# 32x32 transposes on the vector engine, with pairs of bf16 values handled as 32-bit elements

## The chip, the cores and the metric

The kernel runs on one core of one Trainium2 chip. The metric is device time in microseconds (us), median of three runs. A time "of the trace" comes from one further execution recorded by the hardware profiler. The engines are named as the profile names them: PE is TensorE (PEld its weight loads), DVE is VectorE, ACT is ScalarE, POOL is GpSimd, SP issues DMAs.

## The reference, cut to what matters

```python
e = stack([tbl_f[ids[:, f]] for f in range(39)], axis=1)     # 512 samples x 39 fields x 16, float32

x0 = h = e
outs = []
for W in (W0, W1):                                             # W0: 128 x (39*39), W1: 128 x (39*128)
    h = einsum('bfd,bqd,hfq->bhd', x0, h, W)
    outs.append(h)
z = sum(concatenate(outs, axis=1), axis=2)                     # 512 x 256

h = relu(concatenate([z, dense_ctx], axis=1) @ W_top1 + b_top1)   # 272 -> 512
h = relu(h @ W_top2 + b_top2)                                     # 512 -> 256
y = h @ W_top3                                                    # 512 x 1
```

## The kernel before, in words

The 512 samples are worked through in 16 blocks of 32 samples (`BLOCKS`), four blocks to a chunk. Every engine has its own instruction stream, written out by hand in loops, and the streams meet only in counting semaphores. A wait at the head of an instruction also holds everything behind it on the same engine, so the order of the source is the order of the work.

**From a gathered row to `stack`.** For block n, POOL gathers 8 rows for each partition into `emb` (L316; 128 gathers in all, four quarters of the partitions holding eight fields each). The float32 values are split into three bf16 parts whose sum is the value: ACT copies the first (`take_first`), DVE subtracts it (`take_rest`, L402), ACT copies the second (`take_second`), DVE subtracts again and writes the third (`take_third`, L407). All three land in `parts`, 128 partitions x 32 columns x 16 values; seven more fields come into it by three small DMAs of SP (`place_hot`, L289). In `parts` the 32 partitions of a quarter are the samples and the 32 columns are fields and parts. The routine `stack_parts` (L410) turns this round: with one DVE instruction, L416, it transposes every 32x32 square of (partition, column), once for each of the 16 values of the embedding, and writes `stack`, where partitions are fields and columns are samples. The views handed to it are rearranged to "p d c" and "p d b", so the 32 elements of a square lie 32 bytes apart, in what is read and in what is written. There is one such instruction a block, 16 in all.

**Who reads `stack`.** PE multiplies it with 0/1 matrices: `place_middle` (L767), `place_outer` (L789, three matmuls to `outer_ps`, two of them in half 0 and one in half 1) and `place_rows` (L775). ACT copies two of the results to `kept`, and DVE multiplies them (`multiply`, L431 and L433), which gives the pairwise products of the first layer; ACT and DVE split each product in a high and a low part (`take_hi`, L531, and `take_lo`, L442), and PE multiplies the parts with the weights of the layer (`layer_hi` L800 and L801, `layer_lo` L807, `layer_squares` L814).

**The step.** Step n of the main loop finishes block n and prepares block n+1 and the stack of block n+2. On DVE its order is: `multiply(n, 1)`, `take_lo(n, 1)`, `multiply(n+1, 0)`, `split_squares`, `take_lo(n+1, 0)`, `take_rest(n+2)`, `spread_rows(n+1)` (L460, `diag`), `take_third(n+2)`, `stack_parts(n+2)`, and in steps 1 to 3 four or five `one_hot` comparisons (L351) behind it; in step 0 three of them stand ahead of the stack of block 1. On PE its order is: `place_outer(n, 1)`, a share of the second layer (`z2`, L857) or of the MLP, `turn(n-1)` (L823), `place_outer(n+1, 0)`, which needs stack n+1, `layer_hi(n, 0)`, `layer_lo(n, 0)`, `place_middle(n+1)`, two groups of `sum_over_d(n-1)` (L832) with `layer_hi(n, 1)`, `layer_lo(n, 1)` and another share of `z2` between them, `place_rows(n+1)` and `layer_squares(n)`. Step 1 also makes stack 2, so stacks 2 and 3 both come from it. In steps 8 and 12 the MLP of a chunk takes the place of a share of `z2` (`top1`, `top2` L883, `top3` L892). Steps 14 and 15 make no stack, and behind step 15 come the last chunk's second layer (L985) and MLP.

Of the kernel before, what the change touches and what calls it, by code (L numbers as in the profile page):

```python
# [8 lines left out]
F32 = mybir.dt.float32  # L9
# [42 lines left out]
CHUNK_BLOCKS = 4  # L52
# [23 lines left out]
def dlrm_cin_tower(nc, hot_tiles, table, id_first, id_rest, hot_table, hot_ids, hot_bounds, hot_iota,  # L76
                   select, place, ident, masks, w0_ab, w0_ba, w1, wtop1, wtop1_dense, b1, wtop2, b2, wtop3, dense, out):
    with ExitStack() as ctx:
        def sb(name, shape, dt):
            return ctx.enter_context(nc.sbuf_tensor(name, shape, dt))  # L80
# [47 lines left out]
        parts = [sb(f"parts{i}", [P, 32, D], BF16) for i in range(CHUNK_BLOCKS)]  # L128
        rest = sb("rest", [P, PER_QUAD, D], F32)
        stack = [sb(f"stack{i}", [P, BLOCK, D], BF16) for i in range(2)]  # L130
# [197 lines left out]
        def _(dve):  # L328
# [81 lines left out]
            def stack_parts(n, k, first):  # L410

                dve.wait_ge(third_part, n + 1)
                dve.wait_ge(hot_placed[k % CHUNK_BLOCKS], HOT_DMAS * (n // CHUNK_BLOCKS + 1))
                if not first:
                    dve.wait_ge(outer_done, 2 * (n - 1))
                nc.vector.transpose(stack[k % 2][:].rearrange("p b d -> p d b"),  # L416
                                    parts[k % CHUNK_BLOCKS][:].rearrange("p c d -> p d c")) \
                    .then_inc(stack_ready, 1)

            def multiply(n, k, h, first):  # L420
# [41 lines left out]
            def split(n, k, first):  # L462
                take_rest(n, k, first)
                take_third(n, k)
                stack_parts(n, k, n < 2)

            def early_step(n):

                take_lo(n, 1, n == 0)
                split_squares(n)  # L470
                for c, u in MADE[n]:
                    one_hot_columns(c, u)
                take_rest(n + 1, n + 1, False)
                take_third(n + 1, n + 1)
                stack_parts(n + 1, n + 1, True)
                multiply(n + 1, n + 1, 0, False)
                take_lo(n + 1, 0, False)
                spread_rows(n + 1, n + 1)

            def step(n, k, more=2):  # L480

                first = n == EARLY
                multiply(n, k, 1, False)
                if first:
                    take_rest(n + 1, k + 1, False)
                if first:
                    take_third(n + 1, k + 1)
                    stack_parts(n + 1, k + 1, False)
                take_lo(n, 1, False)
                if more:  # L490
                    multiply(n + 1, k + 1, 0, False)
                split_squares(n)
                if more:
                    take_lo(n + 1, 0, False)
                if more > 1:
                    take_rest(n + 2, k + 2, False)
                if more:
                    spread_rows(n + 1, k + 1)
                if more > 1:
                    take_third(n + 2, k + 2)  # L500
                    stack_parts(n + 2, k + 2, False)
                for c, u in MADE.get(n, ()):
                    one_hot_columns(c, u)
# [683 lines left out]
```

## Time and profile before

| what | us |
|---|---|
| median of 3 runs | 271.35 (271.27 to 271.68) |
| the profiled execution's own time | 270.64 |
| its span, first to last instruction | 268.8 |
| mean granted TensorE clock | 0.917 of full |
| DVE busy | 208.9 (78%) |
| PE busy | 203.2 (76%) |
| ACT busy | 154.7 (58%) |
| POOL busy | 139.5 (52%) |

The shares are averages over a start of about 53 us with large transfers, a long row of alike steps, and a tail that has no stack to make. The chain of waits is the view that tells which instruction released which; a busy engine that nobody waits for costs nothing.

### The profile page before, as it was taken

To read this page: it belongs to the slowest core of one execution; us is meant where nothing else is said; L and a number is where in the kernel's file an instruction comes from. 1 tells how busy PE (TensorE), PEld (TensorE's weight loads), DVE (VectorE), ACT (ScalarE), POOL (GpSimd) and SP (SyncE) were. 2 spreads that over 40 slices of the span, in tenths; PEclk is the share of its full clock that TensorE was granted. 3 is DMA by queue.
4 is the path that set the end of the run, shared out by engine and by line. 5 is a ranking of instruction groups with operands and counts; after the bars stand their busy time and mean duration, and the time that the engine had idled before them with its cause. 6 is when DMAs were issued, how large, how long until landed. Compare 5 with 4: busy or idle time off the path is not lost.

```text
span 268.8 us, 4110 instructions
## 1 busy us (share of the span) xinstructions
PE 203.2 (76%) x1456; PEld 156.2 (58%) x1472; DVE 208.9 (78%) x265; ACT 154.7 (58%) x314; POOL 139.5 (52%) x132
## 2 busy tenths in 40 slices
PE   0542851574948678797978889897979897999996
PEld 0131530442635446585857667766767676788894
DVE  3796995799999997989898879898986998870100
ACT  2501715565573836676767677775768676873303
POOL 3877777778777888777777787671000000000000
PEclk9965895596797959999999999999999999999999
DMA  7631780100000000000000000000000000000000
GB/s 226 187 77 18 228 326 9 13 9 11 8 6 6 7 10 8 10 7 12 7 9 6 12 6 9 7 11 2 5 0 0 0 2 0 2 0 1 2 0 3
DMA packets 10985, 8.49 MB, mean 32 GB/s; under 512 B 6547, under 2 KB 10003, under 8 KB 10836
## 3 DMA queue, kind: packets, MB, share of 16 engines
q1 hardware_dynamic: 6148, 5.70, 6.8%
q0 software_dynamic: 4096, 1.06, 4.4%
q10 hardware_dynamic: 720, 1.46, 1.7%
q8 instruction: 12, 0.20, 0.3%
q14 instruction: 9, 0.07, 0.1%
HBM read 7.85 MB, written 0.01 MB: 29 GB/s over the span
## 4 chain that ended last, share of the span: by engine, by line
PE 48%; DVE 21%; issue 8%; ACT 5%; DVEq 0%; ACTq 0%
DVE stack L416 11%; PE h_ps L800 8%; PE sums_ps L832 8%; PE h_ps L807 7%; PE h_ps L801 7%; PE h_ps L985 3%; PE top_ps L857 3%; PE outer_ps L789 3%; ACT products_hi L531 3%; DVE one_hot L351 3%; PE top_ps L883 2%; DVE diag L460 2%; DVE parts L407 2%; DVE rest L402 1%; DVE products L431 1%
## 5 line engine op out<-in xcount | busy, mean ns | idle before, releaser
L316 POOL DMA_INDIRECT emb<-table,rows_sb x128 | 139.3, 1089 | 42.7 <-issue 38.4
L442 DVE TENSOR_TENSOR products_lo<-products,products_hi 128x1024 fp32r<-128x1024 f32 x64 | 59.5, 957 | 18.2 <-ACT products_hi L531 18.2
L531 ACT ACTIVATE products_hi<-products 128x1024 fp32r<-128x1024 f32 x64 | 51.8, 839 | 34.2 <-DVE products L431 33.1
L800 PE MATMUL h_ps<-products_hi,w_hi 128*128 128x512 f32 x96 | 45.1, 470 | 1.7 <-ACT products_hi L531 1.5
L431 DVE TENSOR_TENSOR products<-outer_ps,kept 128x1024 f32<-128x1024 f32 x32 | 40.9, 1277 | 6.4 <-ACT kept L531 4.7
L789 PE MATMUL outer_ps<-stack,select_sb 128*128 128x512 bf16 x34 | 12.9, 468 | 36.4 <-DVE stack L416 28.9
L801 PE MATMUL h_ps<-products_hi,w_lo 128*128 128x512 f32 x96 | 40.1, 418 | 0.0
L416 DVE STREAM_TRANSPOSE stack<-parts 128x512 bf16<-128x512 bf16 x16 | 38.2, 2388 | 0.7 <-DVE parts L407 0.2
L531 ACT ACTIVATE sums<-sums_ps 128x320 f32<-128x320 f32 x61 | 26.7, 437 | 15.0 <-PE sums_ps L832 13.9
L857 PE MATMUL top_ps<-sums,w_sb 128*128 128x128 f32 x234 | 31.5, 279 | 4.3 <-ACT hot_sb L531 2.7
L857 PEld LDWEIGHTS top_ps<-sums,w_sb 128*128 128x128 f32 x234 | 29.4, 191 | 4.9 <-issue 4.0
L807 PE MATMUL h_ps<-products_lo,w_hi 128*128 128x512 f32 x96 | 28.9, 410 | 0.5 <-DVE products_lo L442 0.4
L800 PEld LDWEIGHTS h_ps<-products_hi,w_hi 128*128 128x128 f32 x96 | 19.8, 206 | 10.2 <-issue 4.2
L832 PE MATMUL sums_ps<-diag,h1t 64*128 64x160 f32 x248 | 25.2, 322 | 0.0
L789 PEld LDWEIGHTS outer_ps<-stack,select_sb 128*128 128x128 bf16 x48 | 3.7, 102 | 32.9 <-DVE stack L416 22.6
L807 PEld LDWEIGHTS h_ps<-products_lo,w_hi 128*128 128x128 f32 x96 | 18.6, 197 | 5.7 <-DVE products_lo L442 1.4
L801 PEld LDWEIGHTS h_ps<-products_hi,w_lo 128*128 128x128 f32 x96 | 19.6, 204 | 3.8
L832 PEld LDWEIGHTS sums_ps<-diag,h1t 64*128 64x128 f32 x248 | 17.8, 186 | 6.2 <-issue 4.9
L531 ACT ACTIVATE kept<-outer_ps 128x512 f32<-128x512 f32 x32 | 18.8, 586 | 3.8 <-PE outer_ps L789 2.5
L351 DVE TENSOR_TENSOR one_hot<-hot_all,hot_rows_of_tile 128x1024 bf16<-128x1024 int16 (+1 forms) x28 | 18.6, 727 | 0.2 <-DMA hot_all<-rows_dram 0.2
L823 PE MATMUL turn_ps<-ident_sb,h_sb 128*128 128x128 f32 x64 | 10.7, 294 | 6.8 <-ACT h_sb L531 6.8
L531 ACT ACTIVATE h1t<-turn_ps 128x512 f32<-128x512 f32 x16 | 9.6, 598 | 6.7 <-PE turn_ps L823 6.7
(103 smaller groups left out, 263.5 us busy)
## 6 DMA issues: line engine op xcount, KB each, us to landing
w_sb<-w SPq DMA_DIRECT2D x1, 2496.0 KB, 11.2
emb<-table,rows_sb POOLq DMA_INDIRECT x128, 2.3
wtop_sb<-wtop SPq DMA_DIRECT2D x2, 512.0 KB, 4.0
parts<-hot_sb SPq DMA_DIRECT2D x48, 7.0 KB
hot_all<-rows_dram SPq DMA_DIRECT2D x1, 672.0 KB, 7.3
sums<-hot_table ACTq DMA_DIRECT2D x1, 464.0 KB, 3.9
sums<-w_ab ACTq DMA_DIRECT2D x1, 448.0 KB, 4.5
sums<-w_ba ACTq DMA_DIRECT2D x1, 448.0 KB, 5.5
```

The lines of the kernel that those rows point to most:

```text
L316: nc.gpsimd.indirect_dma_start(emb[k][:, j, :], None, table, bass.IndirectOffsetOnAxis(ap=rows_sb[:, n, j:j + 1], axis=0),).then_inc(gathe ...
L351: nc.vector.tensor_tensor(one_hot[t % RING][:, 0:tiles, :], samples.broadcast_to([P, tiles, CHUNK]), hot_rows_of_tile[:, 0:tiles, :], ALU. ...
L416: nc.vector.transpose(stack[k % 2][:].rearrange("p b d -> p d b"), parts[k % CHUNK_BLOCKS][:].rearrange("p c d -> p d c")) \
L431: nc.vector.tensor_tensor(products[h][:, PIECES[0], :], second.broadcast_to([P, 2, COLS]), others[:, 0:2, :], ALU.mult).then_inc(product_r ...
L442: nc.vector.tensor_tensor(products_lo[h][:, tiles, :], products[h][:, tiles, :], products_hi[h][:, tiles, :].bitcast(F32), ALU.subtract).t ...
L531: return nc.scalar.activation(out_, in_, ACT.Copy)
L789: last = nc.tensor.matmul(outer_ps[:, a, :], select_sb[:, 1 + a, :], s, start=True, stop=True)
L800: nc.tensor.matmul(h1_ps[:], w0_hi[:, w, :], hi, start=(w == 0), stop=False)
L801: nc.tensor.matmul(h1_ps[:], w0_lo[:, w, :], hi, start=False, stop=False)
L807: last = nc.tensor.matmul(h1_ps[:], w0_hi[:, PER_HALF * h + t, :], products_lo[h][:, t, :], start=False, stop=False)
L832: last = nc.tensor.matmul(out_[r][:, g * PER_TILE * SLOTS:(g + 1) * PER_TILE * SLOTS], h1t[rows, 2 * phase + g, :], diag[k % 2][rows, :, c ...
L857: last = nc.tensor.matmul(top_ps[:, 0:CHUNK], w1_sb[:, f, :], sums[:, c % 2, f, :], start=(f == 0), stop=(f == FIELDS - 1))
```

## The change

One instruction is changed, L416 of `stack_parts` (L417 in the new numbering). Both views are read as float32 ahead of the rearrangement, so two neighbouring bf16 values of the embedding (2d and 2d+1) are one 32-bit element. Each instruction then covers 8 squares of 32x32 in place of 16: a partition streams 256 elements of 4 bytes in place of 512 of 2 bytes. The bytes that are read and written, their places and the spacing of 32 bytes are the same.

```diff
@@ stack_parts
                 if not first:
                     dve.wait_ge(outer_done, 2 * (n - 1))
-                nc.vector.transpose(stack[k % 2][:].rearrange("p b d -> p d b"),
-                                    parts[k % CHUNK_BLOCKS][:].rearrange("p c d -> p d c")) \
+
+                nc.vector.transpose(stack[k % 2][:].bitcast(F32).rearrange("p b d -> p d b"),
+                                    parts[k % CHUNK_BLOCKS][:].bitcast(F32).rearrange("p c d -> p d c")) \
                     .then_inc(stack_ready, 1)
```

No instruction is moved, added or removed on any engine, and all waits are the same; the 16 transposes alone differ, in their shape.

## Rows read from the trace of the kernel before

**Rows 1.** The page's engines; the chain of waits, its shares of the span by line.
```profile
PE 203.2 (76%) x1456; PEld 156.2 (58%) x1472; DVE 208.9 (78%) x265; ACT 154.7 (58%) x314; POOL 139.5 (52%) x132
...
by line: DVE stack L416 10.8%; PE h_ps L800 8.0%; PE sums_ps L832 7.9%; issue 7.6%; PE h_ps L807 7.0%; PE h_ps L801 7.0%; PE h_ps L985 3.3%; PE top_ps L857 3.0%; PE outer_ps L789 2.9%; ACT products_hi L531 2.8%; DVE one_hot L351 2.5%; PE to
```
**Rows 2.** Groups by line and shape: xcount | busy us, mean ns | idle before.
```profile
L416 DVE STREAM_TRANSPOSE stack<-parts 128x512 bf16<-128x512 bf16 x16 | 38.2, 2388 | 0.7 <-DVE parts L407 0.2
L442 DVE TENSOR_TENSOR products_lo<-products,products_hi 128x1024 fp32r<-128x1024 f32 x32 | 39.3, 1227 | 10.8 <-ACT products_hi L531 10.8
...
L351 DVE TENSOR_TENSOR one_hot<-hot_all,hot_rows_of_tile 128x1024 bf16<-128x1024 int16 x24 | 15.6, 708 | 0.2 <-DMA hot_all<-rows_dram 0.2
...
L433 DVE TENSOR_TENSOR products<-kept 128x512 f32<-128x512 f32 x16 | 10.9, 682 | 0.0
...
L402 DVE TENSOR_TENSOR rest<-emb,parts 128x128 f32<-128x128 f32 x16 | 4.6, 286 | 0.0
```
**Rows 3.** Chain of waits, one steady step: start us, us, what.
```profile
172.91 2.40 DVE stack L416
...
182.87 0.63 ACT products_hi L531
...
185.06 0.29 DVE parts L407
...
185.38 2.40 DVE stack L416
```
**Rows 4.** Timeline of that step: start, length, instruction, [idle before].
```profile
174.95 1.40 DVE L431 TENSOR_TENSOR products<-outer_ps,kept 128x1024 f32<-128x1024 f32 x1
175.35 0.61 PE L789 MATMUL outer_ps<-stack,select_sb 128*128 128x512 bf16 x2 [1.67 <-DVE stack L416]
```
**Rows 5.** Timeline, PE waiting for stacks 2, 3 and 5.
```profile
55.80 0.61 PE L789 MATMUL outer_ps<-stack,select_sb 128*128 128x512 bf16 x2 [1.61 <-DVE stack L416]
65.73 1.04 PE L789 MATMUL outer_ps<-stack,select_sb 128*128 128x512 bf16 x2 [1.42 <-DVE stack L416]
...
95.73 1.03 PE L789 MATMUL outer_ps<-stack,select_sb 128*128 128x512 bf16 x2 [1.88 <-DVE stack L416]
```
**Rows 6.** Timeline, PE waiting for stacks 0 and 1.
```profile
25.45 1.48 PE L789 MATMUL outer_ps<-stack,select_sb 128*128 128x512 bf16 x3 [6.90 <-DVE stack L416]
41.63 1.06 PE L789 MATMUL outer_ps<-stack,select_sb 128*128 128x512 bf16 x2 [3.39 <-DVE stack L416]
```
**Rows 7.** Timeline, PE around stacks 6 and 10.
```profile
111.53 0.11 PEld L789 LDWEIGHTS outer_ps<-stack,select_sb 128*128 128x128 bf16 x2 [0.36 <-DVE stack L416]
162.88 0.11 PEld L789 LDWEIGHTS outer_ps<-stack,select_sb 128*128 128x128 bf16 x2 [0.35 <-DVE stack L416]
```
**Rows 8.** Stack 3: its timeline row, and the chain of waits behind it, over DVE.
```profile
63.28 2.39 DVE L416 STREAM_TRANSPOSE stack<-parts 128x512 bf16<-128x512 bf16 x1
...
63.70 1.62 issue
65.32 3.32 DVE one_hot L351 x5
```
**Rows 9.** Stretches: length, busy of PE, PEld, DVE, ACT, POOL, granted clock, DMA.
```profile
95.70:100.60 4.90, 4.87 (x12) 3.25 (x12) 4.37 (x7) 1.32 (x2) 4.25 (x3) 0.50 0.06 9
...
224.25:268.80 44.55, 40.24 (x306) 34.52 (x306) 16.19 (x18) 19.90 (x45) 0.00 (x0) 1.00 0.01 1
```
**Rows 10.** Timeline, two gathers of POOL in a steady step.
```profile
173.46 0.95 POOL L316 DMA_INDIRECT emb<-table,rows_sb  x1 [0.30 <-issue]
174.72 0.94 POOL L316 DMA_INDIRECT emb<-table,rows_sb  x1 [0.30 <-issue]
```
**Rows 11.** Weights: issue in the timeline, size and landing; PE's first wait in step 1.
```profile
29.97 0.43 SPq L301 DMA_DIRECT2D w_sb<-w  x1
...
w_sb<-w SPq DMA_DIRECT2D x1, 2496.0 KB, 11.2
...
49.95 0.59 PE L789 MATMUL outer_ps<-stack,select_sb 128*128 128x512 bf16 x1 [7.10 <-DVE dense_hl L519]
```

## Prediction

> **What bounds the kernel now.** I read the page first. No engine is full: DVE is busy 78% of the span, PE 76% [rows 1]. So the busy shares don't tell the bound, and the chain of waits must. It gives the largest single share to the changed instruction, L416, with 10.8% of 268.8 us, which is 29.0 us or twelve executions of 2.39 us [rows 1, 2]. The chain through one steady step shows why [rows 3]: stack (2.40 us, stack 11), then PE's `place_outer` that reads it, PE's layer and sums behind that, ACT's high part at 182.87, DVE's third part at 185.06, and the next stack at 185.38. It is one closed loop of 12.47 us (185.38 - 172.91), and the transpose is a link of it. Behind stacks 3 and 4 it closes over DVE instead: the chain goes from the stack's time on DVE (there mostly written as issue, 1.62 us) to the `one_hot` comparisons that stand next on DVE [rows 8]. The transpose is a link there as well.
>
> The second thing to read is the slack beside it: how much earlier the stack may come before something else ends last. That is PE's idle time right before L789. It is 1.67 us in the steady step [rows 4]. The same wait stands for stacks 7, 8, 9, 11, 12, 13 and 15, within 0.02 us (one row for seven). For stacks 2 to 5 it is 1.61, 1.42, 1.87 and 1.88 us [rows 5] (one row for the last two); for stacks 0 and 1 it is 6.90 and 3.39 us [rows 6]. For stacks 6, 10 and 14 it is only 0.36, 0.35 and 0.35 us [rows 7] (one row for the last two): there PE comes late itself, once because of `hot_sb`, twice because of the MLP.
>
> **The change, cost by cost.** Nothing moves, so there are two questions: how long the new transpose takes, and how much of the difference reaches the end.
>
> The old one takes 2388 ns for 512 elements of 2 bytes in each partition [rows 2]. Other DVE work gives the part that doesn't grow with the elements. The 4-byte rows of 128, 512 and 1024 elements take 286, 682 and 1227 ns, so an element costs (1227 - 682) / 512 = 1.06 ns and an instruction some 0.145 us (682 - 512 x 1.06 = 139; 286 - 136 = 150) [rows 2]. The transpose thus streams for 2388 - 145 = 2243 ns, 4.38 ns an element, four times the plain price, or 140 ns a square. No row here shows a transpose of 4-byte elements, so the new cost has to be bounded.
>
> - If the price is by element or by square, 256 elements in 8 squares cost 2243 / 2 + 145 = 1267 ns. The saving is 1.12 us.
> - The low end: if what makes the element four times as dear belongs to 2-byte elements alone, the new one streams at the plain rate of 4-byte rows, 256 x 1.06 + 145 = 416 ns. The saving is 1.97 us.
> - If the price is by byte, nothing changes: 2388 ns. Rows of this engine do show such a price: 1024 elements of 2 bytes take 708 ns and 1024 of 4 bytes 1227 ns [rows 2], an element being 1.93 times as dear at double width ((1227-145)/(708-145) = 1.92).
> - The high end: if a 4-byte element is four times as dear as a 2-byte one (its two halves each taken through the squares in a pass of their own, with every pass paying double), it costs 256 x 4 x 4.38 + 145 = 4630 ns, a loss of 2.24 us. That is further up than the 1.92 of any row; I keep it for the far end.
>
> I take 1.27 us. The plain price by byte in the rows belongs to operations that run near one element a nanosecond or faster; the transpose stands four times above that, so width is not what limits it. What it has in place of that is a number of elements, far apart, and a number of squares, and both are halved.
>
> The Trainium skill has a rule that says otherwise for both sizes ("Vector Engine (DVE) Microarchitecture Reference", section 3.8, the reshape front-end): the array for 32x32 transposes is pipelined to sustain one element a cycle and lane. The trace disagrees for the 2-byte form: the plain rows show about that rate, 1.06 ns an element, by which 512 would stream in 0.54 us, and the instruction took 2.39 us [rows 2]. If the rule came true for the 4-byte form, the time would be that of the rival "plain rate" below. Against this stands the skill's page "Advanced Engine Details and Errata", section on SBUF cachelines: each access that falls in another 16-byte line pays a penalty. By it the spacing of 32 bytes, which stays, would keep every one of the 256 accesses dear, and the sum would be the one taken here. No row here separates the two.
>
> **What reaches the end.** A saving at stack k shortens the loop by the smaller of 1.12 us and the slack at that place:
>
> - stacks 0 and 1, slack 6.90 and 3.39: 2 x 1.12. In this opening everything behind the stack hangs on it. The 2.5 MB of weights, issued at 29.97 us, land 11.2 us later, near 41.2 us, and PE passes its waits for weights and dense split only at 49.95 us, so moving that part up by 2.24 us does not run into the transfer [rows 11].
> - stacks 2 to 5, slack at least 1.42: 4 x 1.12. Behind stacks 3 and 4 it is DVE's own row of work that is shortened (stack, `one_hot`, `multiply`), and its first follower starts 2.04 us behind the stack's start (63.28 to 65.32) [rows 8], so the price there is DVE's time and is halved like the rest.
> - stacks 7, 8, 9, 11, 12, 13, 15, slack 1.67: 7 x 1.12. Beside PE, DVE's `multiply` is also right behind the stack (174.95 for a stack that started at 172.91), and moves with it [rows 4]. What is late next is PE: of a steady step of 12.47 us it would have 0.55 us of waiting left (1.67 - 1.12).
> - stacks 6, 10, 14, slack 0.36, 0.35, 0.35: 1.06 together. DVE comes 1.12 us earlier there and then waits.
>
> Sum: 13 x 1.12 + 1.06 = 14.56 + 1.06 = 15.6 us. The tail behind the last stack's start, 44.55 us with PE busy for 40.24 [rows 9], keeps its length but for that stack. POOL stays out of it: its gathers in a steady step start 1.26 us apart [rows 10], so eight to a block are 10.1 us. The shortened steady step is 11.35 us, and the gathers run up to four blocks ahead, so POOL would not be late.
>
> Against the profiled execution's own time: 270.64 - 15.6 = 255.0 us. The median of the runs shown lies 0.71 us above that execution (271.35), so the forecast is 255.7 us.
>
> A small term I leave out of the sum and in the range: in the stretch behind stack 5, 95.70 to 100.60, PE was granted half its clock (0.50), the lower of its two levels, after idling, while the tail, like the steady steps, has 1.00 [rows 9]. If the shorter wait kept it up, that step would gain up to about 0.75 us more.
>
> **The rivals.**
>
> - *Plain rate.* The 4-byte form streams as the other 4-byte rows do, in 0.42 us; saving 1.97 us. Then PE's slack ends last nearly everywhere: 2 x 1.97 + (1.61 + 1.42 + 1.87 + 1.88) + 7 x 1.67 + 1.06 = 3.94 + 6.78 + 11.69 + 1.06 = 23.5 us, which gives 271.35 - 23.5 = 247.9 us. For it: four times the plain rate in the old form is odd. Against it: the elements stay 32 bytes apart. Chance 0.14.
> - *In between.* An element of double width costs more than one of single width but less than two, 1.5 to 2.2 us for the instruction; savings of 0.19 to 0.89 us. Over 13 stacks, with 0.19 x 3 or the slacks of 1.06 at the others, that is 3.0 to 12.6 us: 258.7 to 268.3 us. Chance 0.12.
> - *By byte.* The instruction keeps its 2.39 us; the rows for width in [rows 2] speak for it, the distance from the plain rate against it. 271.35 us. It is also the case in which the change doesn't do what it says. Chance 0.06.
> - *Slower: the double pass.* The 4-byte form is dearer than two 2-byte ones. It decides from the point where an element costs over 8.76 ns. In this direction there is no slack that could take it up, so all 16 count, stacks 6, 10 and 14 too: at 4630 ns the loss is 16 x 2.24 = 35.8 us, 307.2 us; a form only a tenth dearer in streaming costs 16 x 0.22 = 3.6 us, 274.9 us. For it: nothing in the trace excludes it, no 4-byte transpose being there. Against it: no row has an element over 1.92 times as dear at double width. Chance 0.08.
>
> **How the numbers follow.** The likeliest case, price by element or square, has 0.60; its own range is 253.5 to 258 us (transpose between 1.15 and 1.4 us, the clock's 0.75 us on top). The range that is to hold 8 in 10 reaches down to the plain rate with a little of the clock's gain, 247.0 us, and up through most of the in-between case, 267.0 us. What it leaves out is the by-byte case, the slower one and the top of the in-between, together under 0.2. No change means within 0.2%, about 0.5 us, which is what a measurement of this kernel can tell. Faster: 0.60 + 0.14 + 0.12 = 0.86. Same: 0.06. Slower: 0.08.
>
> **What would show it.** In the changed kernel's profile the group of L417 should read 128x256 with a mean near 1270 ns; PE's wait before L789 should be near 0.55 us in the steady step, and none at stacks 6, 10 and 14; the steady step should be near 11.35 us. The chain should still name the stack in steady steps, with half its share. The tail should keep its length. A mean near 420 ns with no PE wait left at all would show the plain rate; a mean of 2.39 us the price by byte. The forecast is wrong if the mean is right and the steady step is not shortened by as much, which would mean a second loop with under 1.12 us of slack that I have not seen, with ACT or POOL named before the next stack.

## The result, and the profile after

The changed kernel takes 248.88 us (median of 4, 246.41 to 249.69) where the kernel before took 271.38 us on the same chip: ratio 0.9154, 95% interval [0.9084, 0.9224], 22.5 us faster. Forecast were 255.7 us in a range of 247.0 to 267.0. The time lies in the range, but near the "plain rate" rival (247.9 us) and outside the likeliest case's own range (253.5 to 258). Six further executions gave a median of 249.08 us (ratio 0.9177 [0.9143, 0.9211]).

The page of the changed kernel: engines, shares of the chain by engine, and the chain of waits by line for the whole span. They answer to [rows 1].

```profile
span 247.8 us, 4110 instructions
PE 200.5 (81%) x1456; PEld 156.0 (63%) x1472; DVE 182.8 (74%) x265; ACT 154.2 (62%) x314; POOL 136.6 (55%) x132
PE 65%; DVE 9%; issue 4%; ACT 3%; ACTq 0%; DVEq 0%
by line: PE top_ps L858 12.1%; PE h_ps L801 8.9%; PE sums_ps L833 8.2%; PE h_ps L802 7.7%; PE h_ps L808 7.4%; issue 4.2%; PE h_ps L986 3.6%; DVE one_hot L351 3.5%; PE outer_ps L790 2.8%; PE turn_ps L824 2.6%; PE top_ps L884 2.3%; DVE produc
```

DVE's busy time fell by 26.1 us (208.9 to 182.8), the other engines' hardly at all. The stack, the largest line of the chain before with 10.8%, is no longer among the large ones. The reader should see that DVE's 26 us did not all reach the end: the span fell by 21.0 us.

The changed line itself: number of executions, shortest/median/longest in ns, then who waited for it (us, times). It answers to the first row of [rows 2].

```profile
L417 DVE STREAM_TRANSPOSE stack<-parts x16: 660/679/686, 22.2 to 204.9; 128x256 f32<-128x256 f32 x16
...
PE outer_ps L790: 7.1, 4
PEld turn_ps L768: 6.4, 2
PEld outer_ps L790: 2.5, 10
```

It takes 0.68 us, not 1.27 (forecast) and not 0.42 (plain rate). The saving is 2.39 - 0.68 = 1.71 us an instruction.

The timeline around stack 8, which answers to [rows 4] (start, length, instruction, idle before), and the chain of waits through the same steady step, which answers to [rows 3]:

```profile
123.77 0.68 DVE L417 STREAM_TRANSPOSE stack<-parts 128x256 f32<-128x256 f32 x1
124.51 0.11 PEld L790 LDWEIGHTS outer_ps<-stack,select_sb 128*128 128x128 bf16 x2 [0.23 <-DVE stack L417]
124.51 0.61 PE L790 MATMUL outer_ps<-stack,select_sb 128*128 128x512 bf16 x2
```
```profile
113.32 0.44 PE turn_ps L824 x4
113.76 0.58 PE outer_ps L790 x2
...
116.65 0.74 PE sums_ps L833 x8
...
120.13 0.74 PE sums_ps L833 x8
...
121.08 1.21 PE top_ps L858 x10
...
122.59 1.50 PE top_ps L858 x12
```

Before, the loop ran from PE over ACT and DVE through the stack. Now it never leaves PE: the second layer's matmuls (L858), which filled the time in which PE waited for the stack, are links of the chain themselves. The idle 1.67 us before L789 is gone from PE's rows; only the weight load still shows 0.23 us. The steady step, from one stack's start to the next, went from 12.47 to 10.79 us (112.98 to 123.77).

**Where the 21.0 us of the span came from.** The starts of the 16 stacks in both timelines cut the span into pieces, one behind each stack:

| piece, from the start of | before, us | after, us | saved |
|---|---|---|---|
| the span, to stack 0 | 22.66 | 22.17 | 0.49 |
| stack 0 | 16.18 | 14.52 | 1.66 |
| stack 1 | 14.51 | 12.25 | 2.26 |
| stack 2 | 9.93 | 8.76 | 1.17 |
| stacks 3 and 4 | 15.17, 14.84 | 13.52, 13.19 | 1.65 each |
| stack 5 | 15.75 | 13.42 | 2.33 |
| stack 6 | 12.52 | 15.15 | -2.63 |
| stacks 7, 8, 9, 11, 12, 13 | 12.47 (9 and 13: 13.90) | 10.79 (12.18) | 1.68 to 1.72 each |
| stacks 10 and 14 | 12.51, 12.50 | 12.22 | 0.29, 0.28 |
| stack 15, to the end | 44.55 | 42.90 | 1.65 |

One piece got longer. The timeline of the changed kernel behind stack 6, then stretches of it and, in the second fence, of the kernel before (length; busy of PE, PEld, DVE, ACT, POOL; granted clock; DMA share; GB/s):

```profile
98.18 2.90 PE L858 MATMUL top_ps<-sums,w_sb 128*128 128x128 f32 x12 [2.70 <-ACT hot_sb L532]
...
95.90:98.20 2.30, 0.02 (x1) 0.05 (x1) 2.19 (x5) 1.86 (x7) 1.69 (x3) 0.85 0.07 5
98.20:101.90 3.70, 3.70 (x17) 3.61 (x18) 2.12 (x3) 0.84 (x2) 2.79 (x4) 0.50 0.11 12
101.90:104.50 2.60, 2.60 (x8) 1.87 (x6) 0.96 (x1) 2.53 (x4) 1.99 (x3) 0.53 0.09 8
104.50:107.00 2.50, 2.50 (x16) 1.64 (x16) 1.26 (x3) 0.95 (x4) 2.03 (x2) 1.00 0.06 5
```
```profile
109.39 1.58 PE L857 MATMUL top_ps<-sums,w_sb 128*128 128x128 f32 x12 [2.70 <-ACT hot_sb L531]
...
106.70:109.40 2.70, 0.01 (x1) 0.04 (x1) 2.18 (x5) 2.27 (x7) 1.89 (x2) 1.00 0.07 6
109.40:111.50 2.10, 2.00 (x16) 1.76 (x16) 2.10 (x2) 0.91 (x3) 1.73 (x2) 1.00 0.11 8
```

In both kernels PE idles 2.70 us there for ACT's copy to `hot_sb` (nearer 2.5 us: both traces lack the record of one matmul in this gap, as e5 below shows). Before, the clock stayed at 1.00 and the twelve matmuls took 1.58 us. After, it fell to 0.50, the lower of the two levels, and the same twelve took 2.90 us; it came back near 104.5. Nothing in the change touches these instructions. The kernel before had its own stretch at half clock, one piece earlier (95.70 to 100.60, [rows 9]); there the clock was back at 1.00 before this wait began. That gave two questions for the experiments: why 0.68 us, and what this stretch costs.

### The profile page after: what moved, and what is told of

The parts are those of the page before. It is cut to its first block, busy times and chain, and to the rows that moved or that the text cites. A ratio compares the mean times of both kernels' runs of the same rounds, so it can differ in the third digit from the quotient of the medians.

```text
span 247.8 us, 4110 instructions
## 1 busy us (share of the span) xinstructions
PE 200.5 (81%) x1456; PEld 156.0 (63%) x1472; DVE 182.8 (74%) x265; ACT 154.2 (62%) x314; POOL 136.6 (55%) x132
## 3 DMA queue, kind: packets, MB, share of 16 engines
q0 software_dynamic: 4096, 1.06, 4.8%
## 4 chain that ended last, share of the span: by engine, by line
PE 65%; DVE 9%; issue 4%; ACT 3%; ACTq 0%; DVEq 0%
PE top_ps L858 12%; PE h_ps L801 9%; PE sums_ps L833 8%; PE h_ps L802 8%; PE h_ps L808 7%; PE h_ps L986 4%; DVE one_hot L351 3%; PE outer_ps L790 3%; PE turn_ps L824 3%; PE top_ps L884 2%; DVE products L432 2%; ACT products_hi L532 2%; PE top_ps L871 2%; PE top_ps L876 1%; PE turn_ps L768 1%
## 5 line engine op out<-in xcount | busy, mean ns | idle before, releaser
L316 POOL DMA_INDIRECT emb<-table,rows_sb x128 | 136.4, 1066 | 42.1 <-issue 38.7
L801 PE MATMUL h_ps<-products_hi,w_hi 128*128 128x512 f32 x96 | 44.2, 460 | 5.9 <-ACT products_hi L532 5.9
L432 DVE TENSOR_TENSOR products<-outer_ps,kept 128x1024 f32<-128x1024 f32 x32 | 38.8, 1212 | 7.8 <-ACT kept L532 4.8
L802 PE MATMUL h_ps<-products_hi,w_lo 128*128 128x512 f32 x96 | 39.2, 408 | 0.0
L858 PE MATMUL top_ps<-sums,w_sb 128*128 128x128 f32 x234 | 32.8, 287 | 4.3 <-ACT hot_sb L532 2.7
L858 PEld LDWEIGHTS top_ps<-sums,w_sb 128*128 128x128 f32 x234 | 30.6, 199 | 4.9 <-issue 4.0
L808 PE MATMUL h_ps<-products_lo,w_hi 128*128 128x512 f32 x96 | 28.1, 400 | 0.6 <-DVE products_lo L443 0.5
L790 PE MATMUL outer_ps<-stack,select_sb 128*128 128x512 bf16 x34 | 12.0, 440 | 13.9 <-DVE stack L417 7.1
L461 DVE TENSOR_TENSOR diag<-turn_ps,masks_sb 128x640 f32<-128x640 f32 x16 | 13.1, 816 | 0.0
L824 PEld LDWEIGHTS turn_ps<-ident_sb,h_sb 128*128 128x128 f32 x64 | 8.4, 156 | 7.1 <-ACT h_sb L532 7.0
```

Source lines behind the costliest of these rows:

```text
L316: nc.gpsimd.indirect_dma_start(emb[k][:, j, :], None, table, bass.IndirectOffsetOnAxis(ap=rows_sb[:, n, j:j + 1], axis=0),).then_inc(gathe ...
L432: nc.vector.tensor_tensor(products[h][:, PIECES[0], :], second.broadcast_to([P, 2, COLS]), others[:, 0:2, :], ALU.mult).then_inc(product_r ...
L790: last = nc.tensor.matmul(outer_ps[:, a, :], select_sb[:, 1 + a, :], s, start=True, stop=True)
L801: nc.tensor.matmul(h1_ps[:], w0_hi[:, w, :], hi, start=(w == 0), stop=False)
L802: nc.tensor.matmul(h1_ps[:], w0_lo[:, w, :], hi, start=False, stop=False)
L808: last = nc.tensor.matmul(h1_ps[:], w0_hi[:, PER_HALF * h + t, :], products_lo[h][:, t, :], start=False, stop=False)
```

## The experiments

### What makes the transpose dear (e1)

Fourteen forms are appended behind DVE's last work, on tiles `products`, two executions each. "Apart" is the kernel's own view, "close" walks the tile in order; `2` is bf16, `4` the same bytes as 32-bit elements. The first argument is what is written, the second what is read.

```diff
+            def close(t): return t.rearrange("p (x y) -> p x y", y=32)
+            def apart(t): return t.rearrange("p (b d) -> p d b", b=32)
+            for _ in range(2):
+                nc.vector.transpose(apart(o2), apart(i2))
+                nc.vector.transpose(close(o2), close(i2))
+                nc.vector.transpose(close(o2), apart(i2))
+                nc.vector.transpose(apart(o2), close(i2))
+                (the same four with o4, i4; close with 512 of 4 bytes; halves; copies)
```

> The changed kernel, with 14 forms of transposes and copies appended on the vector engine behind its last work, on a tile of its own, twice each; the output is that of the kernel. What made the old form dear? Theory A (distance and width together): 2-byte elements 32 bytes apart cost about 4.3 ns each, 4-byte ones 2.1 ns, and with the elements next to each other both fall to about 1.06 ns (2-byte 0.69 us for 512, 4-byte 0.41 us for 256). Theory B (width alone): 2-byte elements cost 4.3 ns also when they lie next to each other (2.39 us), 4-byte ones 2.1 ns (0.68 us). Theory C (price by square): half the squares cost half in any form, 2.39 to 1.27 for 2-byte, 0.68 to 0.41 for 4-byte, and lying close changes nothing. The mixed forms (one side apart, one close) tell whether reading or writing carries the price: about half of the surcharge each if both do. Plain copies in the same views tell whether it belongs to the transpose: 0.69 us or less if it does, 2.4 us if any strided walk of 2-byte elements costs this.

Measured, by line (shortest/median/longest ns, forms). The lines follow the order of the diff: L545 to L554 are the four 2-byte transposes (both sides apart, both close, read apart, written apart), L557 to L566 the same four with 4 bytes, L569 is close with 512 elements of 4 bytes, L572 and L575 are the halves, both sides apart. Of the copies, L578 and L581 are apart and L584 is close:

```profile
L545 DVE STREAM_TRANSPOSE products<-products x2: 2372/2382/2391, 229.0 to 242.9; 128x512 bf16<-128x512 bf16 x2
L548 DVE STREAM_TRANSPOSE products<-products x2: 711/711/711, 231.4 to 245.3; 128x512 bf16<-128x512 bf16 x2
L551 DVE STREAM_TRANSPOSE products<-products x2: 1095/1100/1106, 232.2 to 246.0; 128x512 bf16<-128x512 bf16 x2
L554 DVE STREAM_TRANSPOSE products<-products x2: 2312/2344/2376, 233.3 to 247.2; 128x512 bf16<-128x512 bf16 x2
L557 DVE STREAM_TRANSPOSE products<-products x2: 660/665/670, 235.7 to 249.5; 128x256 f32<-128x256 f32 x2
L560 DVE STREAM_TRANSPOSE products<-products x2: 445/445/445, 236.4 to 250.2; 128x256 f32<-128x256 f32 x2
L563 DVE STREAM_TRANSPOSE products<-products x2: 633/637/641, 236.9 to 250.7; 128x256 f32<-128x256 f32 x2
L566 DVE STREAM_TRANSPOSE products<-products x2: 635/638/642, 237.6 to 251.4; 128x256 f32<-128x256 f32 x2
L569 DVE STREAM_TRANSPOSE products<-products x2: 711/711/711, 238.2 to 252.0; 128x512 f32<-128x512 f32 x2
L572 DVE STREAM_TRANSPOSE products<-products x2: 1269/1284/1299, 239.0 to 252.8; 128x256 bf16<-128x256 bf16 x2
L575 DVE STREAM_TRANSPOSE products<-products x2: 430/431/432, 240.3 to 254.1; 128x128 f32<-128x128 f32 x2
L578 DVE COPY products<-products x2: 1235/1268/1300, 240.8 to 254.5; 128x512 bf16<-128x512 bf16 x2
L581 DVE COPY products<-products x2: 396/400/405, 242.1 to 255.8; 128x256 f32<-128x256 f32 x2
L584 DVE COPY products<-products x2: 293/294/294, 242.6 to 256.2; 128x256 f32<-128x256 f32 x2
```

L545 and L557 are the kernel's old and new form, and repeat 2.39 and 0.68 us to within 0.02 us. What the others say:

- The rate, from two sizes of one form: 2-byte apart (2382 - 1284) / 256 = 4.29 ns an element; 4-byte apart (665 - 431) / 128 = 1.83 ns; close (711 - 445) / 256 = 1.04 ns. A part of 0.18 to 0.20 us doesn't grow.
- Width alone costs nothing: close, 512 elements take 711 ns at 2 bytes and at 4.
- Distance costs 4-byte elements some 0.2 us: read apart, written apart or both they take 637, 638 and 665 against 445 ns.
- 2-byte elements **written** 32 bytes apart are the dear case: 2344 ns with the source close, where reading apart alone costs 1100 ns.
- Squares are not the price: the close form has as many of them (16) as the old one and takes 711 ns.
- It is not the transpose alone: a plain copy of 2-byte elements in the same views takes 1268 ns, and 400 ns with 4-byte ones (294 ns close). The 1268 ns lie between the two forecasts for it (0.69 and 2.4 us), so a part of the price is in the strided walk and a part in the transpose. A close 2-byte copy was not measured.

So theory A holds in its direction (distance and width together), B and C fall. A was off in two things: a 4-byte element apart costs 1.83 ns, not 2.1, and the surcharge is not half reading, half writing; the 2-byte write carries nearly all of it. Why such a write is dear stays open; the runs show its price, not its cause.

### Is the sum of savings and slacks right? (e2, e8)

Here the duration is set by hand: one or two further 4-byte transposes, into tiles nobody reads, ahead of each real one.

```diff
+                for t in spill:      # 1 tile in e2, 2 in e8
+                    nc.vector.transpose(t[:].bitcast(F32).rearrange("p b d -> p d b"),
+                                        parts[k % CHUNK_BLOCKS][:].bitcast(F32).rearrange("p c d -> p d c"))
                 nc.vector.transpose(stack[k % 2][:].bitcast(F32)...
```

> The changed kernel with one more 4-byte transpose of the same parts, into a tile that nobody reads, ahead of each of the 16 real ones. DVE then spends 0.58 + 0.68 = 1.26 us on them, which is the duration that the prediction took (1.27). Theory (sum of the smaller of saving and slack): 13 x 1.12 + 1.06 = 15.6 us below before, 255.8 us. Rival (every stack is a link throughout, so the 0.58 us count 16 times over the changed kernel): 248.9 + 9.3 = 258.2 us. Rival (PE is the bound throughout and hides it): 248.9 us, same as the changed kernel.

> The changed kernel with two more 4-byte transposes into tiles that nobody reads ahead of each of the 16 real ones: DVE spends 2 x 0.58 + 0.68 = 1.84 us. Theory (the smaller of saving and slack): the saving against before is 0.55 us, so 13 x 0.55 + 1.05 = 8.2 us below before, 262.7 us, which is 8.0 us above e2. Rival (all 16 count): 9.3 us above e2, 264.0 us. Rival (a threshold, the work between 1.27 and 1.84 us hidden): as e2, 254.7 us.

Measured: e2 254.73 us (ratio 0.9401 [0.9381, 0.9422]), e8 262.29 us (0.9692 [0.9663, 0.9721]). Steady steps, first e2, then e8 (timelines):

```profile
126.17 0.68 DVE L418 STREAM_TRANSPOSE spill<-parts 128x256 f32<-128x256 f32 x1
126.75 0.62 DVE L420 STREAM_TRANSPOSE stack<-parts 128x256 f32<-128x256 f32 x1
127.43 0.60 PE L793 MATMUL outer_ps<-stack,select_sb 128*128 128x512 bf16 x2 [0.51 <-DVE stack L420]
```
```profile
129.80 1.20 DVE L418 STREAM_TRANSPOSE spill<-parts 128x256 f32<-128x256 f32 x2
130.90 0.62 DVE L420 STREAM_TRANSPOSE stack<-parts 128x256 f32<-128x256 f32 x1
131.57 0.60 PE L793 MATMUL outer_ps<-stack,select_sb 128*128 128x512 bf16 x2 [1.02 <-DVE stack L420]
```

With one more, close to the duration that the prediction had taken, the time is 254.7 us where the sum gives 255.8, the steady step 11.30 us where it gives 11.35, and PE's wait 0.51 where it gives 0.55. With two, 262.3 for 262.7, and a wait of 1.02. PE's wait thus goes 1.67, 1.02, 0.51, none as DVE's time falls. e2 speaks against both of its rivals (258.2 and 248.9).

The doses were a little smaller than meant: from the first transpose's start to the last one's end DVE takes 1.20 us in e2 (126.17 to 127.37) and 1.72 us in e8 (129.80 to 131.52), not 1.26 and 1.84. From the first transpose's start to PE's matmul it is 1.26 and 1.77 us, where the kernel before has 2.44 (172.91 to 175.35), so the savings are 1.18 and 0.67 us. With these the sum gives steady steps of 11.29 and 11.80 us (measured 11.30 and 11.81), and against the kernel before on the same chips (270.92 and 271.00) 254.5 and 261.2 us in all (measured 254.7 and 262.3). e8 would then lie 6.6 us above e2 by the sum and 8.2 us if all 16 count. The measured 7.6 us lie between and do not part the two; they do rule out the threshold.

What parts them are the pieces without slack. Behind stacks 6, 10 and 14 they last 13.86, 12.24 and 12.23 us in e2 and 13.87, 12.22 and 12.23 us in e8: the second transpose costs nothing there, while it adds 0.51 us to each steady step. The sum holds place by place in this, but not at stack 6 against the kernel before: there both pieces are over 1.3 us longer than its 12.52, with PE's clock at 0.88 and 0.89.

### What a still shorter transpose is worth (e3)

Both views walk their tiles in order, so `stack` holds the data in another order and the products are of other fields.

```diff
-                nc.vector.transpose(stack[k % 2][:].bitcast(F32).rearrange("p b d -> p d b"),
-                                    parts[k % CHUNK_BLOCKS][:].bitcast(F32).rearrange("p c d -> p d c")) \
+                nc.vector.transpose(stack[k % 2][:].bitcast(F32).rearrange("p b d -> p (b d)")...,
+                                    parts[k % CHUNK_BLOCKS][:].bitcast(F32).rearrange("p c d -> p (c d)")...) \
```

> The changed kernel with the 4-byte transposes walking both tiles in order (elements next to each other, 256 of them, squares of 32 neighbours), so the data come out in another order and the output is not the reference's; all waits are kept. If the close form takes about 0.41 us, 0.27 us less: theory (in steady steps PE is now the bound, slack used up) only the opening and the steps that close over DVE gain, about 5 x 0.27 = 1.3 us, 247.5 us, and the steady step stays at 10.8 us. Rival (the stack is still a link everywhere): 16 x 0.27 = 4.3 us, 244.6 us, steady step 10.5 us. If the close form takes 0.68 us as well, 248.9 us by both.

Measured: the transpose takes 445 ns, 0.23 us less, and the kernel 246.83 us (245.87 to 247.29), 2.0 to 2.2 us below the changed kernel's two medians. That is between the two forecasts, and the total doesn't part them, since in e3's profiled execution the clock happened to stay full behind stack 6 (99.44 to 111.65, 12.21 us, against 15.15) while other steps were slower. The wait for `hot_sb` was the same there (timeline of e3, then two starts of its stacks):

```profile
99.78 1.58 PE L858 MATMUL top_ps<-sums,w_sb 128*128 128x128 f32 x12 [2.46 <-ACT hot_sb L532]
...
122.31 0.45 DVE L417 STREAM_TRANSPOSE stack<-parts 128x256 f32<-128x256 f32 x1
...
132.93 0.45 DVE L417 STREAM_TRANSPOSE stack<-parts 128x256 f32<-128x256 f32 x1
```

The steady step parts them better: 10.62 to 10.66 us, some 0.15 less than 10.76 to 10.79. The theory had it stay at 10.8, and missed in this: two thirds of the 0.23 us still came through. So the changed kernel still had a small part of its steady step hanging on the stack (its weight load waits 0.23 us), and is bound by PE behind that: the chain of e3's steady step names PE alone. PE's slack was nearer 1.8 us than the 1.67 of its matmul row.

### The stretch behind stack 6: the wait and the clock (e4 to e7)

First, the changed kernel again, to learn how far its executions lie apart.

> The changed kernel once more, unaltered, on the same chip as the next three, since its four executions lie 3.3 us apart (246.41 to 249.69). Theory (PE's clock falls in one or another idle stretch, in some executions and not in others): again executions near 246.4 and near 249.6, the lower ones with the higher mean clock. Rival (drift of the chip or of one run): all within 1 us.

Measured: 249.48, 246.58, 248.53, 249.36, 249.37 and 248.81 us. Five within 1 us and one 2 to 3 us lower, which also has by far the highest mean clock (0.979 against 0.924 to 0.945); in the first four executions the lowest, 246.41, had 0.944 and one of 248.15 had 0.945. The extremes fit the theory, the order within the rest does not, so the mean clock alone doesn't give the time. The second profiled execution shows the same length behind stack 6 (97.74 to 112.84, 15.10 us). Its trace has all matmul records, 1472 where the first and the one before have 1456, and shows one more in the idle stretch, so that the wait reads 2.47 us:

```profile
95.23 0.39 PE L790 MATMUL outer_ps<-stack,select_sb 128*128 128x512 bf16 x1
98.09 2.90 PE L858 MATMUL top_ps<-sums,w_sb 128*128 128x128 f32 x12 [2.47 <-ACT hot_sb L532]
```

Then the clock alone: ten matmuls nobody reads, in PE's idle time.

```diff
+                if n == CHUNK_BLOCKS + 1:
+                    pe.wait_ge(outer_ready, 2 * n + 1)
+                    for _ in range(10):
+                        nc.tensor.matmul(outer_ps[:, 0, :], select_sb[:, 0, :], ..., start=True, stop=True)
                 some_z2(0)
```

> The changed kernel with ten matmuls of PE, whose result nobody reads (2.15 us at full clock), at the start of step 5, in the 2.70 us in which PE waits for hot_sb; the wait for hot_sb itself stays where it was. This parts the clock from the wait. Theory (of the 15.15 us between stacks 6 and 7 some 3 us are the half clock): the stretch from 98.2 to 104.5 runs at full clock, the time is about 2.9 us below the profiled changed kernel, 246 to 246.5 us, and the executions lie closer together. Rival (the clock is set by something else): no change, 248.9 us. Rival (the matmuls delay PE): up to 1 us above the changed kernel.

Measured: 247.00 us (median of 6), 2.1 us below the changed kernel on the same chip and a little above the 246 to 246.5 expected, ratio to before 0.9123 [0.91, 0.9147]. Timeline and stretches of e6:

```profile
97.79 2.32 PE L927 MATMUL outer_ps<-select_sb 128*128 128x512 bf16 x10
100.42 1.58 PE L858 MATMUL top_ps<-sums,w_sb 128*128 128x128 f32 x12 [0.31 <-ACT hot_sb L532]
...
97.80:100.40 2.60, 2.31 (x11) 0.89 (x10) 2.15 (x5) 2.17 (x7) 1.99 (x3) 1.00 0.15 6
100.40:106.00 5.60, 5.58 (x37) 4.46 (x38) 4.08 (x6) 4.06 (x8) 4.38 (x5) 1.00 0.08 11
```

The twelve matmuls are back at 1.58 us, and the piece behind stack 6 takes 12.22 us (100.07 to 112.29) where the changed kernel's takes 15.15: 2.93 us of that piece were the clock, as forecast. PE still waited for `hot_sb`. That the ten matmuls are what kept the clock up is likely and not shown by this trace alone, as e3's kept it without them; for it speak the six times, five of which lie below all but the lowest of e5. The whole gained less, since in this execution the piece behind stack 4 was longer (72.26 to 86.67, 14.41 against 13.19), with PE's clock at 0.87 in the stretch 72 to 85 against 0.96. Four of the six executions lie within 0.3 us (246.78 to 247.07), the profiled one at 248.92.

Then the wait: ACT makes the same copy earlier, where it idles for PE anyhow.

```diff
+                if n in TAKEN_OUT:
+                    keep_hot(TAKEN_OUT[n])
                 keep_sums(n - 1, k - 1, sums_c, [2])
...
                 keep_h1(n, False)
-                if n in TAKEN_OUT:
-                    keep_hot(TAKEN_OUT[n])
```

> The changed kernel with ACT's copy hot_sb<-top_ps in steps 3 and 4 moved from behind keep_h1 to ahead of the third copy of sums, where ACT waits for PE anyhow; the same work in all. In the changed kernel PE idles 2.70 us at the start of step 5 for that copy and then runs at half the granted clock to 104.5 us. Theory (this wait and the clock behind it cost what the changed kernel falls short of its slack sum in that step, 15.15 us between stacks 6 and 7): PE starts the second layer near 96.5 instead of 98.18, the wait is under 1.2 us, the clock stays full, and the time is 3 to 3.5 us below the changed kernel, 245.5 us. Rival (only the wait counts, the clock falls all the same): 1.7 us below, 247.2 us. Rival (another wait, h_sb at 97.7, takes its place): 248.9 us.

Measured: 246.35 us (median of 6, 244.92 to 246.75), ratio to before 0.9078 [0.9052, 0.9104]; the changed kernel has 0.9177 [0.9143, 0.9211]. Timeline of e4:

```profile
97.65 1.60 PE L858 MATMUL top_ps<-sums,w_sb 128*128 128x128 f32 x12 [0.80 <-ACT sums L532]
98.96 0.69 DVE L417 STREAM_TRANSPOSE stack<-parts 128x256 f32<-128x256 f32 x1
99.70 0.11 PEld L790 LDWEIGHTS outer_ps<-stack,select_sb 128*128 128x128 bf16 x2 [0.25 <-DVE stack L417]
```

The wait fell from some 2.5 to 0.80 us, the clock stayed full from 98 to 106, and the piece behind stack 6 takes 10.78 us like any steady one, 4.37 less than 15.15. By e6's 12.22 us that is 2.93 for the clock and 1.44 for the wait. Of the 4.37, 1.1 us were lost again ahead of it (stack 6 starts at 98.96, in the changed kernel at 97.83; the stretch 49 to 58 ran at clock 0.86 against 0.96, and 58 to 72 at 0.88 against 1.00). The result is 2.5 to 2.7 us, somewhat less than the 3 to 3.5 expected: the median lies halfway between the theory (245.5) and the rival in which only the wait counts (247.2). The trace, with its full clock, speaks for the theory. It computes the same and is faster than both kernels.

And the same move in the kernel before:

> The kernel before (2-byte transposes) with the same move of ACT's hot_sb copy as in e4. Theory: there the stack ends last, PE's slack at stack 6 is 0.36 us, and PE idling for hot_sb costs almost nothing beyond its clock, so the move brings 0 to 0.4 us, 270.5 to 271 us; the wait is simply handed to the stack, whose PE wait grows from 0.36 to about 1.7 us. Rival (the wait for hot_sb cost time before as well): 1.7 us or more faster.

Measured: 270.46 us against 271.00, ratio 0.9981 [0.9962, 1.0]: half a microsecond, with an interval from none to one. What the move takes off ACT's wait, the stack's wait takes up (timeline of e7; the 0.36 in [rows 7] is the weight load's wait, which is 1.95 here, and PE's own is 1.71):

```profile
106.59 1.60 PE L857 MATMUL top_ps<-sums,w_sb 128*128 128x128 f32 x12 [0.80 <-ACT sums L531]
110.35 0.61 PE L789 MATMUL outer_ps<-stack,select_sb 128*128 128x512 bf16 x2 [1.71 <-DVE stack L416]
```

The same edit is worth some 2.5 us with the short transpose and next to nothing with the long one.

## Why the prediction was right, and where it was wrong

- **The bound: right.** The loop through the stack, read from the chain and not from the busy shares, is what gave way. The steady step fell by 1.68 us of the 1.71 us saved in it.
- **The duration of the new transpose: wrong, and the step that failed.** "I take 1.27 us"; it takes 0.68. The argument that width is not what limits the instruction, and that only number and distance do, was the mistake. Halving the number alone does give 1.28 us (e1, L572, 256 elements of 2 bytes). The other 0.6 us come from the width: a 2-byte element written apart costs 4.29 ns, a 4-byte one 1.83. The low end of the bounds (0.42 us) rested on just that ("belongs to 2-byte elements alone"), and the truth lies nearer to it than to 1.27; I had given it 0.14. That the time fell in the range is owed to that rival, not to the likeliest case.
- **The rows for width were read the wrong way.** The `one_hot` rows [rows 2] are of another kind of operation. For the transpose, lying close, width costs nothing at all (711 ns both ways).
- **The rate, close and apart.** The transpose takes 1.04 ns an element when its elements lie close, whatever their width. This is about the rate of the plain rows (1.06 ns). The Trainium skill's rule of one element a cycle and lane ("Vector Engine (DVE) Microarchitecture Reference", section 3.8) thus agrees for close elements, if the plain rows' rate is taken for the cycle as the prediction did, and doesn't for elements apart (1.83 and 4.29 ns). By the Trainium skill's rule on 16-byte SBUF lines ("Advanced Engine Details and Errata", Memory Cachelines) each access in another line pays a penalty; at a spacing of 32 bytes every access is one, for both widths. The runs agree that both are dearer apart than close. Where the difference between 1.83 and 4.29 ns comes from stays open.
- **The sum of savings and slacks: right as a method.** With the measured 1.71 us it gives 2 x 1.71 + (1.61 + 1.42 + 1.71 + 1.71) + 7 x 1.67 + 1.06 = 22.6 us, 271.35 - 22.6 = 248.7 us, for 248.88 and 249.08 measured; and e2 and e8 hit it at two other durations within 1.1 us. The seven waits of 1.67 us were said to agree within 0.02; the timeline has 1.66 to 1.75 us, which is under 0.2 us in the sum.
- **But not place by place.** The slack of PE at stack 6 was to give 0.36 us; the piece lost 2.63 us, as PE's clock fell in a wait that had been there before. Stack 2's gained 1.17 instead of 1.61. Stack 5's piece gained 2.33 instead of 1.71, where I had left up to 0.75 us for the clock (granted 0.78 over that piece before and 0.88 after); stack 1's gained 2.26, and 0.49 us came ahead of any transpose, which looks like scatter (e7, with the old transpose, has 22.09 us there). These balance in part: the two traces differ by 21.0 us, 1.6 less than the sum. That the medians agree with it to a fifth of a microsecond, well inside their interval, is partly chance. The direction of the clock's term was the error: I let it only gain.
- **The signs named beforehand.** The mean near 1270 ns, the wait of 0.55 us, the step of 11.35 us and the stack still in the chain are all missed in the changed kernel, since they hang on the duration. e2, at 1.20 us, shows them: 11.30 us, a wait of 0.51, and the stack in the chain of its steady steps.
- **Stacks 10 and 14: right.** 0.29 and 0.28 us for 0.35 each. The tail lost 1.65 us, all of it the last stack's saving.
- **POOL: right.** In steady steps of 10.79 us it still isn't in the chain.

## What to carry to other kernels

Where a strided walk over 16-bit data only moves it, try moving pairs as 32-bit elements: the gain here was more than the halved count, because 2-byte writes 32 bytes apart are dear by themselves. To price a saving on a loop, take at every place the smaller of the saving and the idle time of the engine that would be late next, add these up, and check the sum with a dose put in by hand. Once a bound is used up, read every other wait again: the edit of ACT's order was worth next to nothing before this change and 1% after it.

## What the runs showed of the hardware that I had not expected

- DVE transposes of 32x32 squares: 1.04 ns an element close, at 2 and 4 bytes; 1.83 ns with 4-byte elements 32 bytes apart; 4.29 ns with 2-byte elements 32 bytes apart. Reading 2-byte elements apart costs 0.39 us for 512 (711 to 1100 ns), writing them apart 1.63 us (711 to 2344).
- The same idle stretch of PE, 2.5 us, was followed by full clock in the traces of the kernel before and of e3, by half clock at once in both traces of the changed kernel, and by half clock a little later in e2 (0.95 from 101.3 to 102.9, 0.50 from 102.9 to 105) and e8 (0.57 from 104.4 to 106.8). What PE did ahead of it differs little (busy 6.09 of 6.10 us from 100.6 to 106.7 before, 5.08 of 5.20 us from 90.4 to 95.6 after). What decides is open.
- Ten executions of the changed kernel lie up to 3.3 us apart (246.41 to 249.69), about what the clock behind that stretch costs (2.93 us). That it alone makes the difference is not shown.
